# Three context attentions: periods written out without loops, orders of their own for the early periods, and the negated maxima turned in bf16

### Which function is being tuned?

```python
def context_attention(x_q, x_kv, t_vec):          # L0; L2 and L3 have no modulation of the context
    xq, xkv = ada_ln(x_q, t_vec), ada_ln(x_kv, t_vec)   # L3 takes its context as it is
    q = heads(xq @ Wq + bq)
    k, v = heads(xkv @ Wk + bk), heads(xkv @ Wv + bv)
    attn = softmax(q @ k.T / sqrt(8))
    return x_q + (merge(attn @ v) @ Wp + bp)
x = L0(x, context, cond)
x = L1(x, cond, context)      # LN, 1-head attention over the 1500 rows, 3 gated experts
x = L2(x, cond, context)      # self-attention, context attention, MLP
x = L3(x, cond, context)      # the same
```

### Which lines change?

The loops over periods are written out with constants. `maxparts` becomes bf16 and is multiplied by a bf16 copy of the identity. Each attention gets tables that place the context steps (T, K, V) in its early periods: `name:step` puts the step right behind `step`, and `-` ahead of all. In L0 the statistics of batches 5, 6 and 7 go one instruction at a time beside the M steps of three periods, the later modulations (`mods1`) move into the evidence attention in place of seven filling products, the second key buffer is cleared by GpSimd at the start and not by ScalarE, and the queries are stacked from the sync queue and not from ScalarE's. The semaphore increments of `settle` go.

```diff
-def later_periods(body, eng, after_first=None):
+def later_periods(body):
 
     body(None, None, (0, 0, 0), (1, 1, 0))
-    if after_first:
-        after_first()
     body(None, (0, 0, 0), (1, 1, 0), (2, 0, 1))
-    with eng.Fori(0, (B - 4) // 2) as j:
-        body((2 * j, 0, j), (2 * j + 1, 1, j), (2 * j + 2, 0, j + 1), (2 * j + 3, 1, j + 1))
-        body((2 * j + 1, 1, j), (2 * j + 2, 0, j + 1), (2 * j + 3, 1, j + 1), (2 * j + 4, 0, j + 2))
+    for n in range(B - 4):
+        body(*((k, k % 2, k // 2) for k in range(n, n + 4)))
     h = B // 2
...
+        ident_b = sb("ident_b", [D, D], BF16)
...
-        maxparts = sb("maxparts", [D, PAIRS, 2])
+        maxparts = sb("maxparts", [D, PAIRS, 2], BF16)
...
-        def settle(eng):
-
-            eng.sem_inc(settled, 1)
...
-                if modulated:
-                    fill = [*mm[0:8], "T0", *mm[8:10], "T1", *mm[10:12], "T2", "K0", *mm[12:16], "K1", *mm[16:20], "K2",
-                            *mm[20:24], "V0", "V1", "MTa", "MTb", "V2"]
-                else:
-                    fill = [*T3, "K0", "K1", "K2", "V0", "V1", *mm, "MTa", "MTb", "V2"]
-                self.fill = fill
...
+                def moved(eng, n):
+
+                    order, after = self.orders[eng], dict(x.split(":") for x in early[n][eng].split())
+                    fixed = [x for x in order if not context(eng, x) and (n >= 0 or lead(x) == 1)]
+                    return [y for x in ["-", *fixed] for y in ([x] if x != "-" else []) + [z for z in after if after[z] == x]]
+
+                self.early = {(eng, n): moved(eng, n) for n in early for eng in ("pe", "act")}
...
-                self.fill_bank = {**self.steady_bank, **ring_banks(fill)}
+                self.early_bank = {n: {**self.steady_bank, **ring_banks(self.early["pe", n])} for n in early}
+                self.first_bank = ring_banks([n for n in pe if context("pe", n)])
...
-                filling = nxt and not cur and not prev
-                self.bank = self.fill_bank if filling else self.steady_bank
+                n = cur[0] if cur else -1 if nxt else B
+                self.bank = self.first_bank if first else self.early_bank.get(n, self.steady_bank)
...
-                for name in self.fill if filling and eng == "pe" else self.orders[eng]:
+                for name in self.early.get((eng, n), self.orders[eng]):
...
-                            last = pe.transpose(ps[0:2, i * D:(i + 1) * D],
-                                                maxparts[:, i + (4 if name == "MTb" else 0), :], ident[:, :])
+                            last = pe.matmul(ps[0:2, i * D:(i + 1) * D], maxparts[:, i + (4 if name == "MTb" else 0), :],
+                                             ident_b[:, :], start=True, stop=True)
...
-            def later(self, eng, engine, after_first=None):
+            def later(self, eng, engine, beside=None):
                 emit = self.emitter(eng)(engine)
-                later_periods(lambda *batches: self.run(eng, engine, emit, *batches), engine, after_first)
+
+                def step(name, batch, prev, cur, nxt):
+                    emit(name, batch, prev, cur, nxt)
+                    if beside:
+                        beside(name, cur)
+
+                later_periods(lambda *batches: self.run(eng, engine, step, *batches))
 
...
+                        if beside and j == 0 and part == 0:
+                            beside()
...
-                    keep_busy(pe, 2 if k else 10, ring_ps[:, 0, :])
+                    if k:
+                        keep_busy(pe, 2, ring_ps[:, 0, :])
+                    else:
+                        meanwhile()
+                        keep_busy(pe, 3, ring_ps[:, 0, :])
...
                 highest(0)
+                meanwhile()
                 inverse(0)
...
+        EARLY_L0 = {
+            -1: {"pe": "T0:M1.2 T1:M1.6 T2:M2.0 K0:M2.3 K1:M2.7 K2:M2.7 V0:MTb V1:MTb V2:MTb",
+                "act": "T0:- T1:- T2:- k0.0:- K0:- k0.1:- K1:- k0.2:shift1 K2:shift1 V0:shift1 V1:shift1 V2:shift1"},
+            0: {"pe": "T0:M1.1 T1:S6 T2:M1.5 K0:M1.5 K1:S8 K2:M2.2 V0:S11 V1:M2.5 V2:MTb",
+                "act": "T0:E5 T1:E5 T2:E6 k0.0:E6 K0:E6 k0.1:E7 K1:E7 k0.2:E9 K2:E9 V0:E9 V1:E11 V2:shift1"},
+            1: {"pe": "T0:S0 T1:M0.2 T2:M0.5 K0:M0.5 K1:S4 K2:M1.2 V0:M2.5 V1:M2.5 V2:MTb",
+                "act": "T0:E0 T1:E2 T2:E3 k0.0:E3 K0:E3 k0.1:E4 K1:E4 k0.2:E5 K2:E6 V0:E11 V1:E11 V2:shift1"},
+        }
+        EARLY_L2 = {
+            -1: {"pe": "T0:- T1:- T2:- K0:- K1:M0.2 K2:M0.2 V0:M0.6 V1:M1.7 V2:M1.7",
+                "act": "T0:- T1:- T2:- k0.0:- K0:- k0.1:- K1:- k0.2:- K2:- V0:- V1:- V2:-"},
+            0: {"pe": "T0:M0.1 T1:S1 T2:M0.2 K0:M0.2 K1:M0.6 K2:S6 V0:M2.2 V1:M2.7 V2:MTb",
+                "act": "T0:E0 T1:E0 T2:E1 k0.0:E1 K0:E1 k0.1:E3 K1:E3 k0.2:E6 K2:E6 V0:E9 V1:E11 V2:shift1"},
+        }
+        EARLY_L3 = {
+            -1: {"pe": "K0:- K1:- K2:- V0:M0.5 V1:M1.2 V2:M1.3",
+                "act": "k0.0:- K0:- k0.1:- K1:- k0.2:- K2:- V0:- V1:- V2:-"},
+            0: {"pe": "K0:M0.0 K1:S1 K2:S3 V0:S9 V1:M2.7 V2:MTb",
+                "act": "k0.0:E0 K0:E0 k0.1:E1 K1:E1 k0.2:E2 K2:E3 V0:E8 V1:E11 V2:shift1"},
+        }
...
+        def mods_out(step):
+
+            return d0.ps(step) if step == "mods0" else score_ps[:, 1, 1, :]
...
+            stack_queries(sp, queries_ready(d0), a0.qstacked, (0, 1))
             sp.wait_ge(keys_cleared, 1)
-            a0.sync_batch(sp, None, (0, 0, 0))
+            a0.sync_batch(sp, None, (0, 0, 0), lambda: stack_queries(sp, queries_ready(d0), a0.qstacked, (2,)))
...
-            pool.memset(kstack[:, 0, :, :].bitcast(F32), 0.0).then_inc(buffers_ready, 1)
-            pool.wait_ge(buffers_ready, 1)
+            for u in range(2):
+                pool.memset(kstack[:, u, :, :].bitcast(F32), 0.0).then_inc(buffers_ready, 1)
+            pool.wait_ge(buffers_ready, 2)
...
-            pe.wait_ge(loaded_wm, 16)
-            d.bank_free(pe, "mods1")
-            modulations(MODS_LATER, "mods1")
...
+            def later_modulations():
+                pe.wait_ge(d1.dve.sem, d1.dve.after("anchors"))
+                pe.wait_ge(loaded_wm, 16)
+                modulations(MODS_LATER, "mods1")
+
+            evi.tensor(pe, lambda eng: eng.wait_ge(d1.dve.sem, d1.dve.after("qk")), later_modulations)
...
-            act.wait_ge(buffers_ready, 1)
-            fill(key_stack(0)[SHIFT_ROW:SHIFT_ROW + 2, :], bf16_ones[:, :], 1.0).then_inc(keys_cleared, 1)
+            for u in range(2):
+                act.wait_ge(buffers_ready, u + 1)
+                fill(key_stack(u)[SHIFT_ROW:SHIFT_ROW + 2, :], bf16_ones[:, :], 1.0).then_inc(keys_cleared, 1)
             act.wait_ge(d.dve.sem, d.dve.after("scales0"))
             act.wait_ge(values_cleared, VALUES)
-            a0.first_context("act", act, 0)
             act.wait_ge(queries_cleared, 2)
-            for j in range(NJ):
-                a0.first_part("act", act, lambda name, j=j: name in (f"k0.{j}", f"K{j}"))
-                d.to_blocks(act, (j,))
-                stack_queries(act, queries_ready(d), a0.qstacked, (j,))
+            a0.first_part("act", act, lambda name: name in ("T0", "T1"), starts=True)
+            d.to_blocks(act, (0,))
+            a0.first_part("act", act, lambda name: name == "T2")
+            d.to_blocks(act, (1,))
+            a0.first_part("act", act, lambda name: name in ("k0.0", "K0"))
+            d.to_blocks(act, (2,))
+            a0.first_part("act", act, lambda name: name[0] in "kK" and name[-1] != "0")
             a0.first_context("act", act, 2)
-            fill(key_stack(1), mean_mat[:, 0:1], 0.0).then_inc(keys_cleared, 1)
-            act.wait_ge(keys_cleared, 2)
-            fill(key_stack(1)[SHIFT_ROW:SHIFT_ROW + 2, :], bf16_ones[:, :], 1.0).then_inc(keys_cleared, 1)
...
+            def later_statistics(name, cur):
+
+                if cur and cur[0] + STATS_FIRST < B and name in a0.mm:
+                    statistics(cur[0] + STATS_FIRST, (a0.mm.index(name),))
...
+                d.step(dve, dve.tensor_copy(ident_b[:, :], ident[:, :]), "ident")
...
-            for n in (1, 2, 3):
+            for n in range(1, STATS_FIRST):
                 statistics(n)
-            modulations(MODS_LATER, SCALES_LATER, 1)
-            statistics(4)
-            a0.later("dve", dve, lambda: [statistics(n) for n in (5, 6, 7)])
+            a0.later("dve", dve, beside=later_statistics)
...
-            evi.vector(dve)
+            evi.vector(dve, lambda: modulations(MODS_LATER, SCALES_LATER, 1))
```

More of the change, by code:

```diff
@@ L107 @@
 CONSTS = 7
-BUFFERS = 2
+BUFFERS = 3
 VALUES = 3
@@ L320, in pixart_program @@
         consts_ready = sem("constants_ready")
-        settled = sem("settled")
         ev_t = T(6)
@@ L374, in pixart_program, with __init__ @@
         class Heads:
-            def __init__(self, tag, wkey, wval, bkey, bval, hat, modulated=False):
```

(59 more changed lines are left out.)

### What does the profiler show before the change?

How to read it: one execution, slowest core, us unless ns; L and a number is a source line. 1 busy time by engine, 2 the same in 40 slices (tenths; PEclk the granted TensorE clock), 3 DMA queues, 4 the chain that set the end, 5 groups by cost and what they waited for, 6 DMA issues and landing times.

```text
span 989.1 us, 24937 instructions
## 1 busy us (share of the span) xinstructions
PE 868.6 (88%) x9539; PEld 556.6 (56%) x9539; DVE 606.3 (61%) x1273; ACT 507.4 (51%) x754; POOL 361.6 (37%) x481
## 2 busy tenths in 40 slices
PE   5766999999898887778999999888787999999987
PEld 3434777776555434542777777554453466666653
DVE  7557777777332374555677777715464777777825
ACT  5565777775512213312777777441333466667551
POOL 6645666661000106147566664010313333333000
PEclk9677999999989999886999999999789799999999
DMA  9742444437326304307244443010334444443200
GB/s 264 201 112 77 126 127 125 124 95 257 109 114 188 94 0 132 99 16 197 74 122 132 124 125 98 19 63 1 87 94 125 120 126 126 126 124 95 64 2 9
DMA packets 76826, 106.67 MB, mean 108 GB/s; under 512 B 9371, under 2 KB 70427, under 8 KB 76481
## 3 DMA queue, kind: packets, MB, share of 16 engines
q1 hardware_dynamic: 75152, 102.65, 37.4%
q10 hardware_dynamic: 1584, 2.79, 1.0%
HBM read 41.56 MB, written 0.23 MB: 42 GB/s over the span
## 4 chain that ended last, share of the span: by engine, by line
PE 62%; DVE 18%; issue 9%; ACT 5%; POOL 3%; DMA 2%; SPq 1%; ACTq 0%; POOLq 0%; DVEq 0%
PE ring_ps L542 11%; PE oacc_ps L568 11%; PE score_ps L556 10%; PE ring_ps L526 7%; PE ring_ps L519 6%; DVE max_sb L675 4%; PE ring_ps L1174 4%; DVE tok L961 3%; PE ring_ps L532 2%; PE ring_ps L511 2%; PE oacc_ps L334 2%; ACT prob_sb L648 1%; POOL hat_sb L744 1%; DMA prob_sb<-ctx_T 1%; DVE bn_tmp L1686 1%
## 5 line engine op out<-in xcount | busy, mean ns | idle before, releaser
L675 DVE TENSOR_REDUCE max_sb<-ring_ps 128x1 f32<-128x500 f32 x576 | 364.0, 674 | 151.1 <-PE ring_ps L542 150.2
L648 ACT ACTIVATE prob_sb<-score_ps 125x896 f32<-125x896 f32 x288 | 255.1, 919 | 88.0 <-PE score_ps L556 87.0
L542 PE MATMUL ring_ps<-kstack,qstack 128*128 128x500 bf16 x576 | 201.1, 393 | 14.7 <-DVE max_sb L675 8.6
L753 POOL TENSOR_TENSOR key_sb<-key_sb,part_sb 128x500 f32<-128x500 f32 x72 | 81.8, 1136 | 236.8 <-ACT key_sb L630 236.8
L556 PEld LDWEIGHTS score_ps<-qstack,kstack 128*128 128x128 bf16 (+1 forms) x2304 | 138.3, 102 | 48.8 <-ACT prob_sb L648 13.1
L556 PE MATMUL score_ps<-qstack,kstack 128*128 128x112 bf16 (+3 forms) x2304 | 160.5, 214 | 5.9 <-ACT prob_sb L648 5.0
L568 PE MATMUL oacc_ps<-prob_sb,val_sb 125*32 125x168 f32 (+1 forms) x3456 | 139.5, 294 | 1.5 <-ACT prob_sb L648 1.4
L568 PEld LDWEIGHTS oacc_ps<-prob_sb,val_sb 125*32 125x32 f32 x3456 | 97.6, 109 | 48.8 <-issue 19.1
L542 PEld LDWEIGHTS ring_ps<-kstack,qstack 128*128 128x128 bf16 (+1 forms) x576 | 51.3, 98 | 87.7 <-issue 53.8
L744 POOL TENSOR_SCALAR hat_sb<-nat_sb,norm_now 125x128 f32<-125x128 f32 x192 | 87.2, 471 | 4.9 <-POOL norm_now L734 4.9
L760 POOL TENSOR_TENSOR part_sb<-key_sb,part_sb 128x500 bf16<-128x500 f32 x72 | 82.0, 1138 | 5.8
(11 more groups left out here) (217 smaller groups left out, 993.6 us busy)
## 6 DMA issues: line engine op xcount, KB each, us to landing
kstack<-part_sb SPq DMA_DIRECT2D x432, 125.0 KB, 2.4
nat_sb<-ctx_nat SPq DMA_DIRECT2D x22, 672.0 KB
nat_sb<-ctx_T SPq DMA_DIRECT2D x8, 750.0 KB, 4.3
qstack<-qpart_sb SPq DMA_DIRECT2D x24, 224.0 KB, 3.6
w_sb<-ctx_nat SPq DMA_DIRECT2D x5, 672.0 KB
w_sb<-weights SPq DMA_DIRECT2D x1, 3268.5 KB, 12.7
prob_sb<-ctx_T SPq DMA_DIRECT2D x4, 750.0 KB, 6.8
tok<-ctx_nat SPq DMA_DIRECT2D x3, 672.0 KB
```

The source lines that it names most:

```text
L542: last = pe.matmul(ps[:, 0:KB], queries(p, n, D), kstack[:, u, p, j * KB:(j + 1) * KB], start=True, stop=True)
L648: ins = act.activation(dst, score_ps[0:CK, c % 2, :, 0:HALF], ACT.Exp)
L675: ins = dve.tensor_reduce(max_sb[:, p, j:j + 1], ring_ps[:, self.bank[name], 0:KB], AX.X, ALU.max)
```

### How fast was the old version?

| | value |
|---|---|
| measured, median of 3 | 991.41 us |
| the profiled execution, its own time | 990.86 us |
| its span in the trace | 989.1 us |
| TensorE busy | 868.6 us (88%) |
| VectorE busy | 606.3 us (61%) |
| ScalarE busy | 507.4 us (51%) |
| GpSimd busy | 361.6 us (37%) |
| granted TensorE clock, mean of the span | 0.936 |

### What was predicted before the run?

TensorE paces the context attentions (24.98 of 25.00 us), but not their heads. From 991.4: turnings -12.5, loops -1, L0 -19, L2 -5, L3 -2, moved modulations +1, giving 953 us, range 943 to 968.

### What happened to the run time?

Faster: a run takes 3.6% less time than it did.

| | before | after |
|---|---|---|
| measured, median | 990.98 us (4 runs, 989.72 to 997.21) | 956.89 us (4 runs, 953.42 to 958.23) |
| ratio, 95% interval | | 0.9637 [0.959, 0.9683] |
| span of the profiled execution | 989.1 us | 951.6 us |
| TensorE busy | 868.6 us | 839.7 us |
| instructions | 24937 | 22830 |

The account below looks back on a forecast made before the run.

Parts of the forecast that it names:

- The loops: Context attentions: register loops and extra semaphore increments hide behind a full TensorE, so removing them gains only about 1 us.
- The turnings: Context attentions: eight bf16 products replace eight fp32 turnings of the maxima, 0.5 us for each of 24 batches, -12.5 us.
- L0's head: Start of L0, not TensorE-bound: shift turnings move from 71.2 to about 58 us and statistics are spread; net -19 us.
- the later modulations: L0's head: their 5.13 us leave the path before the first score tiles.
- the clearing: L0's head: clearing the second key buffer leaves ScalarE, for which TensorE waited 6.12 us.
- The statistics block: L0: it held VectorE until 82.58; spread over three periods, 3.3 us each fits VectorE's 7 us slack; 5 given back to GpSimd.
- The rival: L0's start: GpSimd is pacemaker; extra memset and ScalarE fill delay first keys 10 us; about 1006 us; slower chance 0.02.
- Its other part: Rival's claim for L2 and L3: their reordered starts stall for 8 us more.
- the evidence attention: Modulations moved there replace seven idle-filling products and cost +1 us.
- L2's head: Start of L2: 24 maxima waited behind the next batch's keys and values, queries ready some 5 us earlier; -5 us.
- L3's head: Start of L3: gain of 2 us, listed with L2's earlier maxima.

### Why was the prediction right in its sum, and where its steps missed?

The forecast was 953 us in a range of 943 to 968; measured were 956.89. The direction and the size are right, but the sum is right by luck: misses of both signs, the largest of 11.5 us, cancel.

**What made the kernel faster.** No one part did; the largest was writing out the loops over periods. From the kernel before, at 991.8 us, writing out the loops and dropping the increments gave 12.5 us (979.3). Clearing the second key buffer on GpSimd gave 5.4 more (974.0), moving the later modulations 2.1 (971.9). Taken back alone from the changed kernel, the bf16 turnings cost 8.8 us (965.7) and the spread statistics 8.3 (965.2), and L3's new order costs 4.5 us that it would have been better without (952.4). Together: 12.5 + 5.4 + 2.1 + 8.8 + 8.3 - 4.5 = 32.6 of 34.9 us. L0's new orders, the queries stacked from the sync queue and L2's order were not isolated. That 2.3 us are left for them is not shown: the sum crosses three comparisons, in which the kernel before measured 991.0, 991.8 and 992.8 us, and by the ratios to it in each the same parts make 37.5 of 36.0 us, where each ratio is known to some 3 to 5 us either way.

**The loops: the step that failed most.** They were put at 1 us, because TensorE was marked busy for 24.98 of 25.00 us and was thought to hide them. Without them, and without the increments, the kernel was 12.5 us faster. In the profiled executions 8.3 us of this lie in the looped periods themselves (2.2 in L0, 1.5 in L2, 4.6 in L3), and 3.8 in a stretch without a loop that varies by as much between like kernels. In L3 a looped period took 24.3 us and a written-out one 23.2, both with TensorE busy nearly from end to end; in the period that was followed, the difference lay in the score products that follow the turnings (the eight small products that transpose the maxima) and the value products behind them, 0.99 us for eight instead of 0.39, and in the start of the next product. The sign stood in the trace before: L3's sixth period, already written out, took 23.41 us where its looped neighbours took 24.26 to 24.59. The Trainium skill, "Perfetto Trace Analysis", section "Identifying the Most-Contended Engine", says that matmul busy time is no good measure of how near TensorE is to its limit; by that rule 24.98 of 25.00 proved nothing, and the trace agrees, with 24.10 of 24.29 us busy in the looped period and 23.22 of 23.25 in the one without. The Trainium skill, "Perfetto Trace Analysis", section "Sequencer Loop", says that a sequencer reads its instructions one by one and works on control instructions itself. That would fit register work between TensorE's steps, which no run here isolates. The increments are not the cause: L3's sixth period, which had them and no loop, went only from 23.41 to 23.24 us when they were taken out.

**The turnings: right mechanism, oversized.** Estimated at 0.52 us for each of 24 batches, 12.5 us; with fp32 turnings put back alone the kernel lost 8.8. The eight products did go from 0.97 to 0.43 us, but the eight value products behind them went from 0.87 to 1.07, so a batch gained 0.34 us in L3 (23.24 to 22.90) and 0.28 in L2 (24.41 to 24.13). Of the 8.8 us, 5.5 stand in the periods of the profiled executions.

**L0's head: right in size, but not term by term.** The first turnings were set for 58 us and began at 57.1, after 71.2 before. The forecast had 5.1 us from the later modulations and 6.1 from the clearing, which make 11.2 of these 13; for the other 2 it had no row. The statistics block was said to hold VectorE and to fit into its slack when spread, with some 5 us given back to GpSimd: the first two periods took 27.94 and 25.62 us against 24.2 in the steady ones, 5.2 us in all, and the chain of waits runs through GpSimd's keys and hats up to 88.2. From before to after the second turnings came 20.8 us earlier, where the net forecast was 19. The rival, that GpSimd's start would pass its extra memset on, fell: with the clearing moved there in the kernel without loops the first turnings came 7.0 us earlier. Its other part, a stall of 8 us in the reordered starts of L2 and L3, came true in part, with 4.5 us in L3. Within the sum the later modulations were priced too high, as 5.1 us on the path: moved on top of the clearing they gave 2.1 us in the medians and 2.6 at the first turnings, because ScalarE's queue of keys, queries and values stood behind them. The last 3.8 us up to the changed kernel's first turnings come with L0's new orders and the queries stacked from the sync queue; they were not isolated. In the evidence attention the moved modulations cost nothing that shows: from its first exponential to its first turned probabilities pass 1.65 us before and after.

**L2's head: failed.** It was to give 5 us, since its maxima waited for work that could come later. They did start earlier: 20.3 us before VectorE's last step ahead of the turnings instead of 15.3. But from VectorE's first step on the self-attention's weighted sums to its last step ahead of the turnings pass 58.8 us before and 59.0 after. The key and value products now stood between the maxima, with a granted clock of 0.58 from 419.5 to 426.1 us, where the maxima began, mostly its lower level of 1.2 GHz, and VectorE waited for them. The timeline of the changed kernel has the first maxima (L657), the key products (L505) and the wait of 2.95 us:

```profile
420.20 2.00 DVE L657 TENSOR_REDUCE max_sb<-ring_ps 128x1 f32<-128x500 f32 x3 [7.03 <-PE ring_ps L528]
421.03 3.67 PE L505 MATMUL ring_ps<-ctxT_sb,w_sb 128*128 128x500 f32 x4
...
425.16 2.50 DVE L657 TENSOR_REDUCE max_sb<-ring_ps 128x1 f32<-128x500 f32 x4 [2.95 <-PE ring_ps L528]
```

This was read from the two traces; no run isolates L2's order.

**L3's head: wrong sign.** It was to give 2 us and cost 4.5, as taking the new order out showed (4.1 us in the traces around it). The maxima waited for the stacked queries in both orders. The old order filled that wait with value products; the new one left TensorE idle for 6.8 us, and put the products between the maxima, eight of them in 1.71 us at a granted clock of 0.65, and the maxima then took 16.4 us and not 14.1.

So, with L0's head counted as the 19 us that it was forecast at, 11.5 us more than forecast from the loops, and 1 more from the evidence attention, stood against 3.7 less from the turnings, 5 less in L2 and 6.5 less in L3: 2.7 less in all, which is most of the way from the forecast 38 us to the measured 34.

### What carries over to other kernels?

A TensorE that is marked busy for a whole period is no proof that loop overhead is hidden: compare a period in the loop with one written out, if the trace has both, before pricing the loop at nothing. Work that can be moved freely belongs into a wait that exists anyway; to put it between the links of a chain bound by another engine, to start that chain earlier, gains nothing if the chain's start waits for something else, such as a DMA. And a cheaper instruction is worth what the stretch with its neighbours shortens, not its own difference.

### What did the runs show of the hardware that was not expected?

Eight bf16 products of 128 columns took 0.43 us in the chain where eight fp32 transposes of the same shape took 0.97, but the fp32 value products behind them took 0.20 us more than behind the transposes.

The stretch from VectorE's last step before L0's last turnings to the same step before L2's first took 216.3 us in the kernel before and 209.6 in the changed one. Kernels whose programs are the same in this stretch differ: the changed one with L3's order taken out took 208.9, and with the statistics in one block 214.4; the kernel before without loops took 212.4 and, with the clearing moved as well, 208.7. The other two took 211.9 (the changed one with fp32 turnings) and 214.6 (without loops, clearing and later modulations moved). The granted clock of the stretch goes with it: 0.89 in the kernel before, 0.90 in the two of 214.4 and 214.6, 0.92 in those from 208.9 to 212.4, and 0.93 in the one of 208.7. So single traces of these kernels differ by up to 5.5 us in this stretch alone for no reason in the program there, and a difference of a few us between two medians needs the periods beside it. The two profiled spans differ by 37.5 us, the medians by 34.1.
